# The output bias of two small attentions: a bf16 product on TensorE, or a gated row that GpSimd adds to the residual stream

**Trace summary.** The page is one execution under the profiler, slowest core; times in us unless marked ns, Lnnn a source line. Parts: engine busy times, 40 slices in busy tenths (PEclk is TensorE's granted clock), DMA queues, the critical chain, the costliest instruction groups (busy, mean ns, idle before and its releaser), DMA issues.

```text
span 1080.7 us, 19308 instructions
## 1 busy us (share of the span) xinstructions
PE 1019.8 (94%) x6248; PEld 879.3 (81%) x6248; DVE 769.9 (71%) x1744; ACT 547.4 (51%) x1488; POOL 193.7 (18%) x271
## 2 busy tenths in 40 slices
PE   5787899999999999989999979999999999999998
PEld 4666577777899888878999968999678888888887
DVE  5786989997888655478888855888474665655554
ACT  3577555533555565567766733666433234234222
POOL 3332211100110232253111100133240010000000
PEclk9898999999999999999999995999899999999999
DMA  9501010001412000000000012444131221221120
GB/s 278 133 10 43 1 13 1 8 12 30 137 59 64 25 13 1 1 2 1 1 0 0 2 29 61 118 116 122 40 99 54 62 82 41 69 78 60 60 77 30
DMA packets 50516, 54.87 MB, mean 51 GB/s; under 512 B 19411, under 2 KB 37661, under 8 KB 49674
## 3 DMA queue, kind: packets, MB, share of 16 engines
q1 hardware_dynamic: 49573, 53.25, 17.0%
q10 hardware_dynamic: 873, 0.72, 0.3%
HBM read 37.84 MB, written 2.58 MB: 37 GB/s over the span
## 4 chain that ended last, share of the span: by engine, by line
PE 83%; DVE 7%; ACT 4%; SPq 2%; DMA 1%; issue 1%; POOL 0%; PEldq 0%; ACTq 0%; DVEq 0%; PEld 0%
PE psum L2319 17%; PE psum L2330 9%; PE psum L395 6%; PE psum L1828 6%; PE psum L1366 6%; PE psum L1589 5%; PE psum L1565 4%; PE psum L2105 4%; PE psum L2121 4%; PE psum L1836 4%; PE psum L1354 3%; PE psum L1294 3%; PE psum L1345 2%; PE psum L1575 1%; PE psum L1606 1%
## 5 line engine op out<-in xcount | busy, mean ns | idle before, releaser
L320 POOL TENSOR_TENSOR rstd<-ve,mhalf 128x1 f32<-128x1 f32 x114 | 76.3, 670 | 537.6 <-DVE ve L315 537.6
L406 ACT COPY work<-psum 128x256 f32<-128x256 f32 (+2 forms) x241 | 99.6, 437 | 131.3 <-PE psum L395 129.5
L395 PE MATMUL psum<-ident,work 128*128 128x128 f32 (+2 forms) x596 | 102.3, 286 | 7.8 <-DVE work L1522 3.3
L2401 ACT CAST h_hi<-work 128x512 fp32r<-128x512 f32 x68 | 42.2, 621 | 122.8 <-DVE work L2472 95.7
L2462 DVE TENSOR_TENSOR work<-psum,work 128x512 f32<-128x512 f32 x68 | 46.9, 690 | 74.9 <-ACT work L2393 74.7
L395 PEld LDWEIGHTS psum<-ident,work 128*128 128x128 f32 (+2 forms) x596 | 72.0, 150 | 21.1 <-DVE work L1522 4.6
L2319 PE MATMUL psum<-x_hi,ew_hi 128*128 128x512 f32 (+1 forms) x272 | 87.3, 402 | 0.2
L2319 PE MATMUL psum<-x_lo,ew_hi 128*128 128x512 f32 (+1 forms) x272 | 85.3, 395 | 0.0
L2319 PE MATMUL psum<-x_hi,ew_lo 128*128 128x512 f32 (+1 forms) x272 | 84.8, 393 | 0.0
L1662 ACT ACTIVATE work<-psum,small 128x77 f32<-128x77 f32 x256 | 80.4, 348 | 3.9 <-DVE small L1699 3.3
L1828 PE MATMUL psum<-early,work 128*128 128x352 f32 x256 | 80.2, 467 | 1.4 <-ACT zone L634 0.9
(11 more groups left out here) (301 smaller groups left out, 2652.2 us busy)
## 6 DMA issues: line engine op xcount, KB each, us to landing
work<-expert_shares SPq DMA_DIRECT2D x64, 256.0 KB, 3.2
zq<-qT_hi SPq DMA_DIRECT2D x64, 128.0 KB, 3.2
early<-in_experts_in SPq DMA_DIRECT2D x17, 384.0 KB, 3.4
zq<-xT_lo SPq DMA_DIRECT2D x32, 128.0 KB, 3.0
x<-in_x_in SPq DMA_DIRECT2D x4, 512.0 KB, 7.2
early<-in_W_in SPq DMA_DIRECT2D x2, 1024.0 KB, 5.4
out_x<-x SPq DMA_DIRECT2D x3, 512.0 KB, 4.4
early<-in_Wk SPq DMA_DIRECT2D x1, 1024.0 KB, 6.5
```

The source lines that it names most:

```text
L320: pool.tensor_tensor(rstd[:, slot:slot + 1], ve[:, slot:slot + 1], mhalf[:, 0:1], ALU.pow).then_inc(s["rstd_ready"], 1)
L395: last = pe.transpose(dst[0:rows, at:at + n], src, ident[0:n, 0:n])
L406: act.copy(dst, src).then_inc(s["tr_copied"], 1)
```

**Old kernel.**

| quantity | value |
|---|---|
| time, median of 3 runs | 1078.95 us (1070.32 to 1083.32) |
| profiled execution, its own time / its span | 1082.48 us / 1080.7 us |
| busy share of the span: PE, DVE, ACT, POOL | 94%, 71%, 51%, 18% |
| chain that ended last: PE, DVE, ACT | 83%, 7%, 4% |
| projection's bias product (L1355) | 32 products, 279.2 to 771.2 us of the span |
| TensorE idle in 300 to 400 us / in 685 to 760 us | 3.2 us / 0.7 us |
| granted TensorE clock, 290 to 300 us / 650 to 668 us | 1.00 / 0.50 |
| stacking transfer (zq<-xT_lo), issue to landing | 3.0 us, median |
| start of the stage of layer 1 / of layer 3 | about 264.9 us / about 647.7 us |

**Reference program.**

```python
x = x + jnp.tanh(g_xattn[1]) * _L1_xattn_ref(_layernorm(x), ctx, ctx, Wq, bq, Wk, bk, Wv, bv, We, be)
x = x + jnp.tanh(g_xattn[3]) * _L3_xattn_ref(_layernorm(x), ctx, ctx, Wq, bq, Wk, bk, Wv, bv, Wo, bo)
# inside: return out @ We + be      (layer 1; layer 3: out @ Wo.T + bo)
```

**Change tried.** The bias product leaves the projection. At the start of each of the two stages SyncE loads the bias row to all 128 partitions (two transfers, issued behind the stage barrier), and GpSimd multiplies it by the gate. For each tile, once its normalised copy has been made, GpSimd adds the row to x; VectorE waits for that addition ahead of its residual update. GpSimd's loop in layer 3 is written out. Wv of layer 2 is now counted on the same semaphore as the bias rows.

```diff
--- before.py
+++ after.py
@@ -238,7 +238,7 @@
             return psum[:, 512 * first:512 * (first + n)].rearrange("p (a b) -> p a b", a=n)[:, :, 0:cols]
 
 
-        ld = {n: sem(f"ld_{n}") for n in ("x0", "x1", "x2", "x3", "ctx", "gate", "masks", "small", "wk2", "wq2", "wv2",
+        ld = {n: sem(f"ld_{n}") for n in ("x0", "x1", "x2", "x3", "ctx", "gate", "masks", "small", "wk2", "wq2",
                                           "wo", "bias", "fp4_gate", "fp4_up", "fp4_down", "late", "ffn2",
                                           "shares", *(f"share{n}" for n in range(RING)), "rows_out", "pairs_in", "out",
                                           "experts", "keys", "stacked")}
@@ -288,7 +288,7 @@
         q_s = stage_sems("fp4w", "m_ready", "r_ready", "ready", "misc", "amax", "gw", "tables")
         a_s = {l: stage_sems(f"att{l}", *FRONT, "s_ready", "s_read", "exp_done", "y_ready", "y_read",
                              ) for l in (0, 1, 3)}
-        q13 = stage_sems("att13", "q_ready", "hi_done", "lo_done", "o_ready", "on_ready")
+        q13 = stage_sems("att13", "q_ready", "hi_done", "lo_done", "o_ready", "on_ready", "biased")
         tiles_before = {1: 0, 3: T}
         a_s[2] = stage_sems("att2", "stat_ready", "rstd_ready", "xn_ready", "x_filled", "x_hi", "x_lo", "s_ready",
                             "max_done", "exp_done", "norm_done", "pt_filled", "pt_hi_done", "pt_copied", "y_ready", "y_read")
@@ -414,6 +414,7 @@
         probT = carve(work, at, (KT, P))
         onorm = carve(work, at, (1024,))
         onormT = carve(work, [at[0] - 3 * D], (2, P))
+        gated_bias = carve(work, [at[0] - 2 * D], (D,))
         pT_hi = [rounded(f"pT_hi{k}", work_at, word, [P, KT, P]) for k, word in
                  enumerate((common + 2 * KT * P, at[0] + 2 * D))]
         pT_lo = rounded("pT_lo", work_at, common + 3 * KT * P, [P, KT, P])
@@ -1031,7 +1032,7 @@
                     unit(fold_keys, folds // 8, folds % 8)
                     folds += 1
                 if t == 14:
-                    pe.wait_ge(ld["wv2"], 16)
+                    pe.wait_ge(ld["bias"], 32)
                 for _ in range(VALUES.get(t, 0)):
                     unit(project_wide_values, wide)
                     wide += 1
@@ -1127,7 +1128,7 @@
                     for k in range(KD):
                         unit(take_gate_up, (t - 5) // 3, k)
                 if t == 12:
-                    act.wait_ge(ld["bias"], 16)
+                    act.wait_ge(ld["bias"], 32)
                     act.copy(brow[:], braw).then_inc(q_s["tables"], 1)
             load_gate_up(act, 0, ld["fp4_gate"])
             act.wait_ge(ld["gate"], 16)
@@ -1230,15 +1231,40 @@
             lead_pool(pool, f_s[0])
             end_stage(pool, "pool")
 
+        BIAS_ROW = {1: 0, 3: 4}
+
+        def load_bias(sp, l):
+
+            cols = slice(BIAS_ROW[l] * D, (BIAS_ROW[l] + 1) * D)
+            for a, z in ((0, 96), (96, P)):
+                sp.dma_start(gated_bias[a:z, :], bias_rows[0:z - a, cols]).then_inc(ld["bias"], 16)
+
+        def gate_bias(pool, l):
+
+            pool.wait_ge(ld["bias"], {1: 64, 3: 96}[l])
+            pool.tensor_scalar(gated_bias, gated_bias, {1: tg[:, 1:2], 3: tg[:, 3:4]}[l], None, ALU.mult
+                               ).then_inc(q13["biased"], 1)
+            pool.wait_ge(q13["biased"], {1: 0, 3: T + 1}[l] + 1)
+
+        def add_bias(pool, l, t):
+
+            pool.wait_ge(a_s[l]["xn_ready"], t + 1)
+            pool.tensor_tensor(xt(t), xt(t), gated_bias, ALU.add).then_inc(q13["biased"], 1)
+
         def att1_pool(pool):
             s = a_s[1]
-            for t in range(3, T):
-                ln_root(pool, t, t % 2, s)
+            gate_bias(pool, 1)
+            for t in range(2):
+                add_bias(pool, 1, t)
+            for t in range(3, T + 1):
+                if t < T:
+                    ln_root(pool, t, t % 2, s)
+                add_bias(pool, 1, t - 1)
                 n = t - 4
                 if 0 <= n < 8:
                     value_blocks(pool, 3, n)
                 if n == 8:
-                    query_ones(pool, 3, s["rstd_ready"], t + 1)
+                    query_ones(pool, 3, q13["biased"], t + 1)
             for j in range(GT):
                 ln_root(pool, j, j, f_s[1])
             for n in range(W12_LEAD):
@@ -1248,18 +1274,14 @@
         def roots_pool(pool, s, then, behind=None, start=0, pieces=0):
 
 
-            first = (start + 3) // 2 if behind else 1
-            for t in range(2 * first):
-                if t > 2:
+            gate_bias(pool, 3)
+            for t in range(T + 1):
+                if 2 < t < T:
                     ln_root(pool, t, t % 2, s)
-                if behind and t >= start + 2:
+                if t > 0:
+                    add_bias(pool, 3, t - 1)
+                if start + 2 <= t < T:
                     split_pool(pool, behind, t - start - 2)
-            with pool.Fori(first, T // 2) as i:
-                for p in range(2):
-                    ln_root(pool, 2 * i + p, p, s)
-                if behind:
-                    for p in range(2):
-                        split_pool(pool, behind, 2 * i + p - start - 2)
             for j in range(GT if then is f_s[3] else 2):
                 ln_root(pool, j, j, then)
                 if behind and j == 0:
@@ -1351,9 +1373,8 @@
                 pe.wait_ge(s["tr_copied"], unit)
                 wait(pe, s["y_read"], t)
                 for k in range(nt):
-                    pe.matmul(bank[7][:, 0:D], onormT[:, k, :], Wo[l][:, k, :], start=k == 0, stop=False)
-                pe.matmul(bank[7][:, 0:D], ones3[:], brow[:, row * D:(row + 1) * D], start=False,
-                          stop=True).then_inc(s["y_ready"], 1)
+                    last = pe.matmul(bank[7][:, 0:D], onormT[:, k, :], Wo[l][:, k, :], start=k == 0, stop=k == nt - 1)
+                last.then_inc(s["y_ready"], 1)
 
             def values(t, chunk, unit):
 
@@ -1509,6 +1530,7 @@
                                       ALU.subtract).then_inc(f_s[3]["gw_ready"], 1)
                 if has(t - 2):
                     dve.wait_ge(s["y_ready"], t - 1)
+                    dve.wait_ge(q13["biased"], {1: 0, 3: T + 1}[l] + t)
                     dve.scalar_tensor_tensor(xt(t - 2), bank[7][:, 0:D], gate, xt(t - 2), ALU.mult,
                                              ALU.add).then_inc(s["y_read"], 1)
                 if isinstance(t, int) and t == T + 1:
@@ -2563,7 +2585,7 @@
                 sp.dma_start(scratch[2][name], attn_in[2][name]).then_inc(ld["wq2"], 16)
             load_x(3)
             sp.dma_start(raw_d[:, :, 0:FI], fp4_in[2]).then_inc(ld["fp4_down"], 16)
-            sp.dma_start(scratch[2]["Wv"], attn_in[2]["Wv"]).then_inc(ld["wv2"], 16)
+            sp.dma_start(scratch[2]["Wv"], attn_in[2]["Wv"]).then_inc(ld["bias"], 16)
             sp.dma_start(braw, bias_rows).then_inc(ld["bias"], 16)
             sp.dma_start(b1c[:], ffn1_in[2]).then_inc(ld["wo"], 16)
             for l in (1, 2):
@@ -2586,6 +2608,7 @@
             for t in range(2):
                 stack_queries(sp, 1, t)
             end_stage(sp, "sp")
+            load_bias(sp, 1)
             for t in range(2, T):
                 stack_queries(sp, 1, t)
                 if 2 <= t < 4:
@@ -2597,6 +2620,7 @@
             for t in range(2):
                 stack_queries(sp, 3, t)
             end_stage(sp, "sp")
+            load_bias(sp, 3)
             for t in range(2, T + 3):
                 if t < T:
                     stack_queries(sp, 3, t)
```

**Predicted.** The prediction took TensorE to set the pace in the two small attentions (83% of the chain of waits). Its terms, -3.8 us saved and +2.8 us slip, summed to -1 us, about 1078 us, range 1066 to 1089.

**Effect.** The edit cost 0.81% of the run time.

| | before | after |
|---|---|---|
| time, median of 9 runs each | 1077.36 us (1069.20 to 1084.40) | 1083.70 us (1081.78 to 1094.47) |
| ratio after / before, 95% interval | | 1.0081 [1.0042, 1.012] |
| profiled execution, its time / its span | 1082.48 / 1080.7 us | 1086.66 / 1084.9 us |
| GpSimd busy, instructions | 193.7 us, 271 | 216.9 us, 305 |
| TensorE matmuls | 6248 | 6216 |

The account below looks back on a forecast made before the run.

Parts of the forecast that it names:

- the cost of the new wait: Start of layer 1's small attention: VectorE's normalisation, the exponential and TensorE's first probabilities slip by some 2.8 us, counted as +2.8 us.
- the saving: Both small attentions: one bf16 product less for each tile on TensorE, 32 x 0.12 = 3.8 us saved on the path.
- the row's landing: Start of the first small attention: bias row loaded after the barrier at 264.9 us, landing near 268.5 us.
- the slip of the exponential: First small attention: GpSimd's root starts about 271.3 us instead of 266.34, so the exponential slips by some 2.8 us.
- The strongest way to the other side: Start of first small attention: idle time drops TensorE to 1.2 GHz, about 1087 us, inside 2%; no separate chance given.
- 0.12 us a tile for the product: Both small attentions: next transposes start 0.12 us after the product starts, so its own 0.28 us overstates the saving.
- in the body the additions fit: Stage bodies: GpSimd's additions, 0.75 us each in a tile period of about 6.5 us, come several tiles before VectorE's residual.
- Layer 3's start, counted as nothing: Start of layer 3's stage: TensorE runs at half clock and is itself late by more than the slip; nothing counted.

**Why the prediction was wrong: a small wait, foreseen, let TensorE's clock fall.**

The forecast was 1078 us, about 1 us less than before; the kernel took 1083.70 us, a ratio of 1.0081 [1.0042, 1.012]. The direction was wrong: the cost of the new wait was put too low, and the saving too high.

**Main cause.** At the start of layer 1's small attention, GpSimd takes its first root only after the bias row has landed (266.99 us), been gated, and been added to two tiles. The root starts at 269.37 us instead of 266.34, TensorE stands still for 1.54 and 0.86 us, and within the second of these its granted clock falls to 0.50 and stays there for 13.6 us, where it was 1.00 before. At ScalarE's cast of the fifth tile's queries, a mark that every trace has, the stage is 6.75 us behind. With only that root put back ahead of the gating, all 32 additions kept, this loss was gone (18.85 us from the stage's start to that cast, against 25.42 in the changed kernel and 18.67 before), and the kernel took 1075.16 us, a ratio of 1.0004 [0.9959, 1.0049]. With only the late root put into the kernel before, its trace lost 6.9 us at the same place; its total rose by 3.5 us only, to 1077.61 us, a ratio of 1.0031 [0.9995, 1.0066], which by itself doesn't exclude no change; in that trace layer 3's start and what follows layer 3 ran at a better clock than in the trace of the kernel before. The totals fit the cause: of the kernels tried, the two whose traces kept the clock up at the start of layer 1 had runs down to 1068.95 us (the root put back) and 1070.73 us (the wait filled with idle products), and the three whose traces lost it had none under 1074.95 us.

**The wait was foreseen, its price was not.** The prediction put the row's landing near 268.5 us (its own terms, two issues of 0.6 us and 3 us to land, add up to 269.1; the row was there by 266.99) and the slip of the exponential at 2.8 us; it slipped by 1.9 us, counted from the start of the stage. It slipped less because the row came early, but not by as much as that, since the normalisation behind the root met an addition and took 0.80 us instead of 0.40. The prediction then took the slip itself for the cost, +2.8 us. That term measured +6.75 us. With TensorE given ten more idle products through the same wait the clock stayed at 1.00, and the stage was 1.6 us late instead of 6.75: the wait costs 1.6 us, the fallen clock 5.1 us. This is the step that failed: the term of +2.8 us priced the wait by its length and put the fall of the clock at nothing.

**The strongest way to the other side was the right one.** The prediction named it: TensorE drops to 1.2 GHz behind the added idle time. It priced it at 7.5 to 10 us, where the fallen clock cost 5.1, and left it out of the sum, though the trace before had shown the same pattern at the start of layer 3: 3.87 us of idle time at the barrier, then 0.50. The Trainium skill, "TensorE: Matmul & The Clock Gate", Part 1, says that "the default state is throttled, and activity releases the throttle". The trace agrees: the clock fell while TensorE stood still and came back to 1.00 at 286.0 us, when it had been working without a pause since 273.04 us.

**The saving: right in layer 1, lost in layer 3.** The prediction took 0.12 us a tile for the product, from the start of the next transposes and not from the product's own 0.28 us. Layer 1's body gained 0.11 us a tile, so that reading was right. Layer 3 gained nothing (+0.22 us over 11 tiles). There GpSimd also splits expert weights, its roots come late, right behind a split of 1.8 us, and the addition that follows a root runs just when VectorE normalises: 757 ns instead of 410 on average, and TensorE waits up to 0.34 us in about every second tile. With the additions of layer 3 cut to one column the normalisation took 413 ns and the period was 6.62 us a tile instead of 6.77. The prediction had said that in the body the additions fit; it asked whether GpSimd had time, not what it would collide with. Of the forecast 3.8 us, 1.26 us came in the eleven tiles of layer 1's body, and layer 3's body gave none.

**Layer 3's start, counted as nothing, showed no loss.** GpSimd is late there too (its root comes 5.6 us behind the stage's start, against 1.4 before), but TensorE is at half clock from about the barrier on, and still long after that root. From the stage's start to the fifth cast it took 26.2 us after and 27.5 us before; the difference goes the other way, as the clock came back 21.7 us behind the start after and 23 us before. In two traces in which it came back early, that stretch took 20.2 us with the root 4.5 us behind the start (the additions of one column only) and 20.2 us with no late root in layer 3 (the kernel before with layer 1's root made late).

**What stays open.** In layer 1 the change lost 6.75 - 1.26 = 5.5 us. The traces' sum is +4.2 us, the medians differ by 6.3 us, and the ratio stands for 0.0081 x 1077 = 8.7 us. The two traces aren't of typical runs: the profiled run of the kernel before lies 5.1 us above its median, that of the changed kernel 3.0 us above its own. The rest of the difference goes with the clock too. Each run has its mean granted clock on record: over the 35 runs of the kernel before that were taken beside the experiments it goes from 0.987 (1067.70 us) to 0.970 (1084.40 us), and in runs at 0.971 to 0.973 the two kernels take about the same, 1081.1 to 1084.2 us before and 1081.8 and 1082.2 us after. The median is 0.980 before and 0.968 after. By an estimate, the 13.6 us at 0.50 in layer 1 take 13.6 x 0.5 / 1084 = 0.006 off that mean, about half of the fall. Where the other half lies isn't shown: at the start of layer 3 the clock came back 7 and 7.7 us behind the start in two traces and more than 20 us behind it in the other four, which is worth about 7 us, and the change may make the late recovery more frequent by shifting when the stage begins. One trace a kernel can't show it, and it was not tried.

**What to carry to other kernels.**

When work moves to an idle engine, look first at what that engine does at the start of a stage: a job put ahead of a small instruction that others wait for (here a root of 0.55 us) delays them all. Price a new standstill of TensorE at the start of a stage not by its length but with the clock that may fall behind it: 1.6 us of wait cost 6.75 us here. In the body, ask not only whether the helper has time, but which instruction of VectorE runs at the same moment.

**What the runs showed of the hardware.**

- With TensorE standing still for 1.54 and 0.86 us, 0.45 us of matmuls between them, the granted clock fell to 0.50 within the second standstill, and stayed there for 13.6 us; in the run with additions of one column in layer 3 it fell before the first one, of 1.56 us, had ended. Ten more idle products (18 in place of 8, 4.05 us in all) in the same wait kept it at 1.00.
- VectorE's 128x256 f32 normalisation, 0.41 us alone, ended 0.15 us behind a GpSimd addition of the same shape that it met, whether it began 0.07 us (0.82 us long) or 0.20 us behind its start (0.68 us long); begun 0.46 us behind the start of an addition (with the root put first), it took 0.41 us. GpSimd's additions stayed at 0.70 to 0.74 us. The Trainium skill, "SBUF — State Buffer", section "SBUF: two separate sides", calls the ports that VectorE and GpSimd share "an exclusive lock, not a bandwidth split". The traces agree in that VectorE's instruction ends only behind the addition; not all of its 0.41 us comes behind it, only 0.15.
- The same instructions behind the same barrier, at the start of layer 3, came back to full clock after 7 us in one trace and after 23 us in another, a difference of 7 us in a kernel of 1077.
